# Four places for gathered embedding rows in place of three

### What does this kernel compute?

```python
e = jnp.stack([tbl_0[ids[:, 0]], ..., tbl_38[ids[:, 38]]], axis=1)      # (2048, 39, 16)
for i, S in enumerate([128, 128, 128]):
    Wr = Ws[i].reshape(39, h.shape[1], S)
    out = relu(einsum('bfd,bgd,fgs->bsd', x, h, Wr) + b[i])             # x = e, and h = e at first
    if i != 2:
        h, direct = out[:, :64], out[:, 64:]
    else:
        direct = out
    outs.append(direct)
z = sum(concatenate(outs, axis=1), axis=-1)
h = relu(concatenate([z, dense_ctx], axis=1) @ W_top1 + b_top1)
y = relu(h @ W_top2 + b_top2) @ W_top3
```

### Which lines change?

The rows buffer gets a fourth place. The head's gathers take in six of the ten of tile 3. Round 0 then issues the last four of tile 3 and the first three of tile 4, round 1 the last seven of tile 4, and rounds 2 to 5 the ten of tile j + 3 as before. The wait for a place's earlier store stands ahead of the first gather that writes into it.

```diff
-AHEAD = 3
+AHEAD = 4
...
 def gathers_at(j, i):
 
-    return range(i * GATHERS[j] // POOL_UNITS, (i + 1) * GATHERS[j] // POOL_UNITS)
+    wanted = [(tile, g) for tile, first, end in ROUND_GATHERS.get(j, []) for g in range(first, end)]
+    return wanted[i * len(wanted) // POOL_UNITS:(i + 1) * len(wanted) // POOL_UNITS]
...
-EARLY_OF_TILE2 = GATHERS[2]
+EARLY_OF_TILE3 = 6
+
+ROUND_GATHERS = {0: [(3, EARLY_OF_TILE3, GATHERS[3]), (4, 0, 3)], 1: [(4, 3, GATHERS[4])]}
+ROUND_GATHERS.update({j: [(j + 3, 0, GATHERS[j + 3])] for j in range(2, TILES - 3)})
...
-            gather(2, range(EARLY_OF_TILE2))
+            gather(2, range(GATHERS[2]))
+            gather(3, range(EARLY_OF_TILE3))
             if EARLY_LO:
                 pool.wait_ge(lo_made["pool"], EARLY_LO)
 
             for j in range(TILES):
                 los = [(l, u) for l, u in ORDER if kind_of(l, u) == "pool" and not (l == 0 and j == LAST)]
-                if j + AHEAD < TILES:
-                    pool.wait_ge(x_stored[j % AHEAD], 16 * in_slot(j, STORES))
-                late = list(range(EARLY_OF_TILE2, GATHERS[2])) if j == 0 else []
+                slot_free = set()
                 for i, (layer, u) in enumerate(los):
                     if not lo_on_vector(j + (layer == 0), layer, u):
                         make_lo(pool, j + (layer == 0), layer, u)
-                    if late:
-                        gather(2, [late.pop(0)])
-                    if j + AHEAD < TILES:
-                        gather(j + AHEAD, gathers_at(j + AHEAD, i))
+                    for tile, g in gathers_at(j, i):
+                        if tile >= AHEAD and tile not in slot_free:
+                            pool.wait_ge(x_stored[tile % AHEAD], 16 * in_slot(tile - AHEAD, STORES))
+                            slot_free.add(tile)
+                        gather(tile, [g])
```

### What did one profiled run look like?

How to read it: one execution, slowest core, us unless ns; L and a number is a source line. 1 busy time by engine, 2 the same in 40 slices (tenths; PEclk the granted TensorE clock), 3 DMA queues, 4 the chain that set the end, 5 groups by cost and what they waited for, 6 DMA issues and landing times.

```text
span 359.6 us, 4922 instructions; the slowest of 8 cores (352.7 to 359.6 us)
## 1 busy us (share of the span) xinstructions
PE 319.3 (89%) x1193; PEld 215.7 (60%) x1193; DVE 291.0 (81%) x300; ACT 235.5 (66%) x344; POOL 260.3 (72%) x181
## 2 busy tenths in 40 slices
PE   0056699888999999899999999999999999998997
PEld 0034587857565666466566666666666666666756
DVE  0404778898999997999989999999999999996900
ACT  0410669579749873797578767876787678737621
POOL 4873199999898999599969998996567656763620
PEclk9995599999999999899999999999999999999995
DMA  6867677984994799659855947494629300000000
GB/s 172 234 141 129 125 143 141 210 175 57 182 215 84 175 177 195 130 137 211 174 125 104 220 86 138 88 220 83 148 74 217 75 0 2 0 2 2 0 0 2
DMA packets 23393, 43.09 MB, mean 120 GB/s; under 512 B 15525, under 2 KB 17838, under 8 KB 21522
## 3 DMA queue, kind: packets, MB, share of 16 engines
q1 hardware_dynamic: 18990, 37.71, 51.1%
q10 hardware_dynamic: 1815, 4.40, 4.4%
q0 software_dynamic: 2560, 0.66, 3.1%
HBM read 42.07 MB, written 0.97 MB: 120 GB/s over the span
## 4 chain that ended last, share of the span: by engine, by line
PE 62%; DMA 18%; POOL 6%; issue 5%; ACT 3%; SPq 3%; DVE 2%; DVEq 0%; ACTq 0%; POOLq 0%
PE bank L735 26%; PE bank L724 23%; PE bank L712 11%; DMA x_pairs<-x_rows 7%; DMA x_rows<-embedding_rows 5%; DMA embedding_rows<-in_tables,table_row 5%; POOL embedding_rows L478 3%; POOL z_lo_pool L396 3%; PE bank L772 2%; ACT z_hi_pool L836 1%; ACT bank L858 1%; SPq L458 1%; DMA ids_and_starts<-in_ids_and_starts 1%; PE bank L758 1%; SPq L520 1%
## 5 line engine op out<-in xcount | busy, mean ns | idle before, releaser
L396 POOL TENSOR_TENSOR z_lo_pool<-z_pool,z_hi_pool 128x1024 fp32r<-128x1024 f32 (+3 forms) x96 | 182.0, 1902 | 53.1 <-ACT z_hi_pool L836 48.9
L735 PE MATMUL bank<-z_full,w_full 128*128 128x512 f32 (+6 forms) x318 | 132.6, 553 | 0.0
L836 ACT ACTIVATE z_hi_pool<-z_pool 128x1024 fp32r<-128x1024 f32 (+3 forms) x98 | 82.7, 859 | 56.4 <-DVE z_pool L629 55.5
L478 POOL DMA_INDIRECT embedding_rows<-in_tables,table_row x80 | 77.8, 972 | 27.7 <-DVE z_lo_pool L396 12.5
L858 ACT ACTIVATE bank<-bank,biases 32x512 f32<-32x512 f32 (+1 forms) x134 | 80.1, 598 | 26.8 <-PE bank L712 14.4
L629 DVE TENSOR_TENSOR z_pool<-x_wide,bank 128x1024 f32<-128x1024 f32 (+2 forms) x90 | 83.8, 953 | 4.8 <-ACT bank L858 3.8
L735 PEld LDWEIGHTS bank<-z_full,w_full 128*128 128x128 f32 (+3 forms) x318 | 60.3, 192 | 45.1 <-issue 40.3
L724 PE MATMUL bank<-z_hi_pool,w_hi 128*128 128x512 f32 (+5 forms) x169 | 72.2, 431 | 4.8 <-ACT z_hi_pool L836 4.5
L629 DVE TENSOR_TENSOR z_full<-x_wide,bank 128x1536 f32<-128x1536 f32 (+5 forms) x45 | 70.6, 1569 | 0.0
L712 PE MATMUL bank<-z_lo_pool,w_hi 128*128 128x512 f32 (+5 forms) x169 | 61.0, 429 | 3.8 <-POOL z_lo_pool L396 3.7
L724 PE MATMUL bank<-z_hi_pool,w_lo 128*128 128x512 f32 (+5 forms) x169 | 62.7, 375 | 0.0
(11 more groups left out here) (41 smaller groups left out, 161.2 us busy)
## 6 DMA issues: line engine op xcount, KB each, us to landing
x_wide<-x_rows SPq DMA_DIRECT2D x28, 640.0 KB, 14.0
x_pairs<-x_rows SPq DMA_DIRECT2D x21, 390.0 KB
x_pairs<-x_rows SPq DMA_DIRECT2D x21, 156.0 KB
x_base<-x_rows SPq DMA_DIRECT2D x21, 78.0 KB
embedding_rows<-in_tables,table_row POOLq DMA_INDIRECT x80, 6.8
x_wide<-x_rows SPq DMA_DIRECT2D x4, 320.0 KB, 9.3
top<-in_Wt SPq DMA_DIRECT2D x2, 512.0 KB, 4.9
x_pairs<-x_rows SPq DMA_DIRECT2D x5, 195.0 KB
```

The source lines that it names most:

```text
L396: eng.tensor_tensor(lo[r], z_of(kind, n)[r, m, cols], hi[r].bitcast(F32), ALU.subtract).then_inc(lo_made[kind], 1)
L478: pool.indirect_dma_start(out=rows[:, j % AHEAD, g * DIM:(g + 1) * DIM], out_offset=None, in_=t["tables"], in_offset=bass.IndirectOffsetOn ...
L735: ins = nc.tensor.matmul(acc[:, cols], w_of, z_full[r, n % FULL_RING, c - c0, cols], start=(c == 0), stop=(final and c == c1 - 1))
L836: nc.scalar.activation(z_hi[kind][r, n % HI_RING[kind], m, 0:COLS[j]], z_of(kind, n)[r, m, 0:COLS[j]], ACT.Copy).then_inc(hi_made[kind], 1)
```

### What were the times without the change?

| what | us |
|---|---|
| time, median of 3 runs (lowest, highest) | 358.47 (358.07, 359.59) |
| the profiled execution's own time | 361.12 |
| its span, slowest core (core 7); spans of the eight cores | 359.6; 352.7 to 359.6 |
| TensorE matmuls busy | 319.3 (89%) |
| VectorE busy | 291.0 (81%) |
| ScalarE busy | 235.5 (66%) |
| GpSimd busy | 260.3 (72%) |
| the 80 gathers on GpSimd (L478), busy | 77.8, 972 ns each |
| matmuls L712 idle until a low part of GpSimd (L396) was made, 40 to 103 us | 3.7, 6 times |
| VectorE idle until x_pairs had landed, at 140.72 us | 2.61, once |

### What was expected?

The prediction took the matmul engine to bound the kernel from about 181 us on, so gains must come earlier: 358.5 us less 2.5 us for GpSimd's relief, nothing for the pair wait, gives 356.0 us, range 353.2 to 358.8.

### Faster or slower?

Slower: a run takes 1.3% more time than it did.

The kernel became slower. It took 364.76 us in the median of 10 executions (362.85 to 368.41), against 359.41 us (358.07 to 361.5) for the kernel before; the ratio is 1.0132, with a 95% interval of 1.0099 to 1.0165. The profiled execution took 363.55 us, its span on the slowest core (core 7) is 362.0 us.

The account below looks back on a forecast made before the run.

Parts of the forecast that it names:

- they cost the head nothing that is waited for: Head: six added gathers take 7.3 us of GpSimd, which was idle 12.46 us there, so nothing waits for them.
- The relief of GpSimd: Rounds 0 and 1: three gathers fewer in each free 5.8 us of GpSimd; about half, 2.5 us, was counted as gain.
- The wait for tile 4's pairs: VectorE's 2.6 us wait, until 140.6 us, on one core: expected to shift with the work, not vanish; counted as nothing.
- The stretch from 181 us: From about 181 us on: matmul engine busy 36.00 of 36.00 us, so nothing gained there; earlier gains carry through unchanged.
- The way to the other side that was named: Head: six gathers fall among tile 0's first wide loads, which land later; with no gain, about 1.5 us lost, 360.0 us.

### Why was the prediction wrong?

**The main cause.** The change put six indirect gathers directly behind the twenty of the head. On the four cores of die 0, ScalarE then learned late that TensorE had finished tile 0's layer 0: on core 1 it started at 42.72 us, 7.5 us after the last matmul had ended, where the kernel before starts within 0.10 us. Against a run in which the six are left out and all else stays (0.9944) they cost about 1.9%, or 7 us. With no gather of tile 3 in the head, and the fourth place kept, the ratio was 0.9998 (0.9951 to 1.0045) and no core was late. With the six kept in the head, but held back until that signal had passed, the ratio was 0.9989 (0.9944 to 1.0035) and no core was late; that run and its kernel before ran on a second chip, on which the changed kernel was not measured.

**The step that failed.** The prediction said of the six gathers in the head that "they cost the head nothing that is waited for", since GpSimd sat idle there for 12.46 us and needs 7.3. The idle time was there, and GpSimd was ready in time. What the step left out is what the issue of gathers does to others: a signal between two other engines, and SyncE's issues (three in 3.66 in place of 1.23 us), lag meanwhile on half of the cores. In the kernel before the signal is on time on all cores: the last head gather begins at 29.1 to 30.3 us and the signal is due at 34.8 to 37.1 us. With three gathers more it was 1.1 to 3.7 us late on die 0, with six 2.3 to 7.5 us.

The slowest core of before, core 7, shows no sign of this, but other cores of the same execution do. SyncE's six wide loads of tile 0, issued while GpSimd issues gathers, on core 1 and then on core 4, kernel before:

```profile
21.88 6.55 SPq L464 DMA_DIRECT2D x_wide<-x_rows  x6
...
22.02 2.94 SPq L464 DMA_DIRECT2D x_wide<-x_rows  x6
```

Cores 2 and 3 take 4.91 and 3.98 us for them, core 7 3.83 us. The lag was there before the change; only nothing urgent fell into it.

**The relief of GpSimd, put at 2.5 us: right in direction by one ratio, and not found in the traces.** With the six gathers left out of the head altogether, and seven in each of rounds 0 and 1, the ratio was 0.9944 (0.9903 to 0.9986), about 2.0 us of the slowest core. The traces show less. On core 4 TensorE's waits for GpSimd fell from 3.3 to 0.9 us and its waits for ScalarE rose from 1.6 to 2.5 us, but the stretch from ScalarE's first 32-row ACTIVATE to the end of tile 2's layer 1 fell from 70.49 to 70.25 us only, and its mean over the eight cores went from 70.26 to 70.29 us. That the waits removed were slack beside VectorE, which makes the products, fits this, but was not tested. With six plain loads in the head in place of the six gathers, and the same relief after it, the ratio was 0.9983, its interval reaching to 1.0023. So the relief is worth between nothing and 1%, and I cannot give it closer.

**The wait for tile 4's pairs, counted as nothing: it did not vanish, as was said, but it grew.** On the profiled slowest core it went from 2.61 to 3.17 us, and a wait of 1.00 us for tile 3's pairs was added. The last gather of tile 4 hardly moved there (89.73 us, 89.28 before). The stores of the gathered rows are issued earlier but stand behind the wide loads; tile 4's took 22.86 in place of 15.67 us.

**The stretch from 181 us, in which nothing was to be gained: right.** TensorE is busy 36.00 of 36.00 us in it before and after.

**The way to the other side that was named** was that the six gathers fall among tile 0's wide loads, for 1.5 us, a time of 360.0 us. The place, the head, was right; the way and the size were not. My first explanation afterwards, that the gathers disturb because they overlap the loads that SyncE issues for tile 1, fell too: with those loads held back until 41.65 us on core 1 the signal was still 6.0 us late there.

The Trainium skill (Perfetto Trace Analysis, section "DMA Instruction — SWDGE (GPSIMD)") says that the row of such a DMA ends when its descriptors have been generated, not when its data has moved. The profile agrees: a row of 973 ns against 7.3 us from issue to landing in the kernel after. It is a reason not to take the end of the last gather's row for the end of its effect; ScalarE came free 4.4 to 6.4 us after the start of that row on cores 0, 1 and 3, and 0.6 us before it on core 2.

**What stays open:** why half of the cores is hit, and by what way a gather holds up other engines' signals. Which half is not fixed: SyncE's issues lag on die 0 in the traces of the kernels before and after and of the four runs made on one chip, and on die 1 in those of the two made on a second chip (the six gathers held back, the six plain loads). The half that lags is also the half for which the trace holds fewer semaphore records (3715 to 3916 on cores 0 to 3 and 5060 to 5097 on cores 4 to 7 of the kernel after; 3790 to 4043 on cores 4 to 7 and 5077 to 5104 on cores 0 to 3 with the plain loads). Every execution counted here was recorded, so whether the signals would be late without the recording is not shown either. No run tells the making of the indirect descriptors from their mere duration or from the scattered reads.

### What carries over to other kernels?

Idle time of GpSimd was not free room for indirect gathers here: a run of 23 or 26 of them, 0.27 to 0.31 us apart, delayed a signal between two other engines by up to 7.5 us. So see what the critical chain passes between engines from the end of such a run to some 6 us after its last gather, and place the gathers behind it. Look at all cores, by median over executions, before reading the slowest core's trace: here core 7 was the slowest of the profiled execution and showed nothing of the cause, before or after, while SyncE's slow issues on core 1 told of it before the change. And do not price a relief by the sum of the waits that it removes: here 2.4 us of TensorE's waits for GpSimd went on one core, and the distance between two landmarks, the start of ScalarE's first 32-row ACTIVATE and VectorE's copy in layer 1 of tile 2, stayed within 0.3 us.

### What did the runs show of the hardware?

- A signal from TensorE to ScalarE, 0.10 us otherwise, took up to 7.5 us on cores 0 to 3 of the changed kernel, in which GpSimd issued 26 indirect gathers 0.27 to 0.31 us apart, and 0.10 us on cores 4 to 7. With 23 in a row it took up to 3.7 us, with 20 about 0.10 us on all cores.
- Which cores lag is not the same everywhere: SyncE took 8.73 us for six wide loads on core 5 in one trace of a second chip and 8.00 and 8.01 us on cores 5 and 7 in the other, with 3.83 us at most on cores 0 to 3; in the kernel before it took 6.55 us on core 1 and 2.94 us on core 4.
- While the last of the 26 gathers were issued, SyncE's issues came up to three times as slowly on core 1 (3.66 us for three in place of 1.23), while core 4 of the same execution, with its last head gather at 37.12 us, issued the same three in 1.13 us.
- Six plain loads of 128 rows of 64 bytes took GpSimd 3.27 us to issue; six gathers of as many rows take 7.3 us, by six times (0.94 + 0.27). The Trainium skill (DMA: Bandwidth & Descriptors, section "SWDGE vs HWDGE vs iDMA") says that for direct and indirect DMAs of GpSimd alike a core of it computes the descriptors in software. No run here shows the descriptors, but the two kinds differ twofold in time, and only with the gathers was the signal late.
